# An output norm's inverse root, by a power or by a guess and Newton steps, and the hand-written orders of five queues

## The chip, the cores and the metric

The kernel runs on the 8 cores of one Trainium2 chip. Every core does the same program on its own four sequences, and no core talks to another. The metric is the device time in microseconds of the slowest core. A core has five engines that run their own queues of instructions in order: TensorE (PE in the profile, with its weight loads as PEld), VectorE (DVE), ScalarE (ACT), GpSimd (POOL) and SyncE (SP), which here only issues DMAs. They wait for one another by semaphores alone.

## The reference, cut to what matters

The input is `x` of 32 sequences, each 256 tokens of 128 numbers. One layer has three parts:

- `x = x + 0.5 * ffn(layernorm(x))`: a gate picks 2 of 8 experts by token and weighs them; each expert is 128 to 256, SiLU, 256 to 128. The kernel computes all 8 experts and multiplies each by its weight, which is 0 for those not picked.
- `x = x + attn(layernorm(x))`: 16 heads of size 8, each with two query and two key streams (rotary positions, causal). `attn = softmax(s1) - lam * softmax(s2)`, and `out = attn @ v`. Then each head's 8 outputs are normalised: `out * rsqrt(mean(out*out) + 1e-6)`, scaled by a weight, and projected by `Wo`.
- `x = x + 0.5 * ffn(layernorm(x))` again, with the same weights.

The change touches how `rsqrt(mean(out*out) + 1e-6)` is computed: 32 values for each of 128 partitions in each sequence (2 blocks of 128 queries, 16 heads).

## The kernel before, in words

A core has four sequences, numbered 0 to 3, and works on the feed-forward parts in blocks of two sequences: blocks 0 and 1 are the first part (sequences 0, 1 and 2, 3), blocks 2 and 3 the second. Every piece of work is a step with a kind, a number (block or sequence) and a unit. The same name stands in the queue of each engine that has a share in it: `DN 1 3` is a matmul step on PE and an addition on DVE.

- Feed-forward, for block n: `F stats`, `F rstd`, `F shift`, `F normalise` are the layer norm on DVE, POOL, DVE, ACT (lines 364 to 397). `FXT` turns the block on PE, and ACT and DVE split it into a high and a low half. `FG` are the gate's logits, `F exp` (ACT) and `F gate` (DVE, seven parts, lines 697 to 756) choose the experts. `UP n u` is expert u's first layer (six matmuls of 512 columns, then SiLU on ACT), `DN n u` its second (16 matmul passes, then DVE adds four tiles into `xs`, line 767).
- Attention, for sequence s: `LN stats`, `LN rstd`, `LN shift`, `normalise` and `XT` as above; `QK` (two units) and `V` project. `rotate`, `left`, `low` on POOL and `high`, `mid` on ACT make three bf16 parts of the queries and keys, and SP's `stack` steps copy them into `qs` and `kd` by twelve DMAs. `S s u` (12 units) are scores whose maxima DVE takes (line 889). `NM`, `max left`, `max mid`, `max low` turn the maxima and split them in three on PE, ACT, DVE and POOL, and SP stores and loads them (lines 494 to 502) as rows of the queries. Then `T s u` (12 units) are the same scores turned, less their maxima, and ACT takes their exp (line 667). `O s g` (4 units) weighs the values.
- Output norm: `NT` turns the outputs on PE and DVE divides them by the softmax sums (lines 790 to 804). POOL's `streams` adds the two weighted streams and squares (552 to 560), DVE's `ms` sums each head's squares and adds the epsilon (901 to 905), POOL's `rms` raises that to the power -0.5 (564), POOL's `scaled` multiplies (566 to 577). `OT` turns the result, `OP` projects it, and DVE's `OP` adds it to `xs` (908).

Block 2 starts its norm when `OP` of sequences 0 and 1 are done, block 3 when those of 2 and 3 are.

The order of the steps in each queue is written out by hand as text, in `PLANS` at the top of the file; PE's text also decides which of the eight PSUM banks a step gets, round and round, and whose reader it must wait for. PE's order decides most. In these lines of it the scores of sequence 0 stand among the last steps of block 1:

```
UP 1 3, UP 1 4, UP 1 5, UP 1 6, DN 1 0, DN 1 1, S 0 0, S 0 1, S 0 2, DN 1 2, UP 1 7, S 0 3, ...
```

Within a queue nothing overtakes: an engine that waits for a step's input holds up all behind it.

Of the kernel before, what the change touches and what calls it, by code (L numbers as in the profile page):

```python
# [77 lines left out]
FXT 0 0, FG 0 0, UP 0 0, UP 0 1, UP 0 2, DN 0 0, UP 0 3, UP 0 4, UP 0 5, DN 0 1, UP 0 6, UP 0 7, FXT 1 0, DN 0 2, DN 0  # L78
3, DN 0 4, DN 0 5, DN 0 6, DN 0 7, UP 1 0, UP 1 1, UP 1 2, XT 0 0, QK 0 0, QK 0 1, V 0 0, XT 1 0, FG 1 0, QK 1 0, QK 1
1, UP 1 3, UP 1 4, UP 1 5, UP 1 6, DN 1 0, DN 1 1, S 0 0, S 0 1, S 0 2, DN 1 2, UP 1 7, S 0 3, S 0 4, S 0 5, S 0 6, S  # L80
0 7, S 0 8, S 0 9, S 0 10, S 0 11, DN 1 3, DN 1 4, S 1 0, S 1 1, NM 0 0, DN 1 5, DN 1 6, DN 1 7, V 1 0, T 0 0, T 0 1,
T 0 2, S 1 2, T 0 3, S 1 3, T 0 4, S 1 4, T 0 5, S 1 5, S 1 6, S 1 7, O 0 0, S 1 8, O 0 1, S 1 9, T 0 6, T 0 7, S 1
10, S 1 11, T 0 8, XT 2 0, NM 1 0, T 0 9, T 0 10, QK 2 0, QK 2 1, T 0 11, O 0 2, O 0 3, V 2 0, XT 3 0, T 1 0, NT 0 0,
T 1 1, T 1 2, QK 3 0, T 1 3, QK 3 1, T 1 4, T 1 5, O 1 0, T 1 6, T 1 7, O 1 1, S 2 0, S 2 1, T 1 8, T 1 9, S 2 2, S 2
3, T 1 10, T 1 11, S 2 4, S 2 5, S 2 6, S 2 7, S 2 8, OT 0 0, O 1 2, S 2 9, S 2 10, O 1 3, S 2 11, OP 0 0, V 3 0, NM 2
0, NT 1 0, S 3 0, S 3 1, S 3 2, S 3 3, T 2 0, S 3 4, T 2 1, S 3 5, T 2 2, S 3 6, T 2 3, T 2 4, S 3 7, S 3 8, O 2 0, S
3 9, OT 1 0, T 2 5, S 3 10, T 2 6, S 3 11, T 2 7, T 2 8, OP 1 0, NM 3 0, O 2 1, T 2 9, T 2 10, T 2 11, O 2 2, O 2 3,
FXT 2 0, T 3 0, T 3 1, NT 2 0, T 3 2, T 3 3, T 3 4, T 3 5, O 3 0, T 3 6, FG 2 0, T 3 7, T 3 8, O 3 1, T 3 9, T 3 10, O
3 2, T 3 11, UP 2 0, UP 2 1, OT 2 0, O 3 3, UP 2 2, NT 3 0, OP 2 0, UP 2 3, UP 2 4, UP 2 5, DN 2 0, DN 2 1, UP 2 6, DN
2 2, OT 3 0, UP 2 7, OP 3 0, DN 2 3, DN 2 4, DN 2 5, DN 2 6, FXT 3 0, DN 2 7, FG 3 0, UP 3 0, UP 3 1, UP 3 2, UP 3 3,  # L90
UP 3 4, UP 3 5, UP 3 6, UP 3 7, DN 3 0, DN 3 1, DN 3 2, DN 3 3, DN 3 4, DN 3 5, DN 3 6, DN 3 7
# [4 lines left out]
0, DN 0 1, FXT 1 0, DN 0 2, DN 0 3, DN 0 4, DN 0 5, DN 0 6, DN 0 7, LN stats 0 0, LN shift 0 0, LN stats 1 0, LN shift
1 0, XT 0 0, QK 0 0, QK 0 1, XT 1 0, V 0 0, QK 1 0, FG 1 0, QK 1 1, F gate 1 0, F gate 1 1, F gate 1 2, F gate 1 3, F
gate 1 4, F gate 1 5, F gate 1 6, DN 1 0, S 0 0, DN 1 1, S 0 1, S 0 2, DN 1 2, S 0 3, S 0 4, S 0 5, S 0 6, S 0 7, S 0
8, S 0 9, S 0 10, DN 1 3, S 0 11, DN 1 4, max left 0 0, S 1 0, DN 1 5, S 1 1, DN 1 6, lambda 0 0, DN 1 7, V 1 0, LN
stats 2 0, S 1 2, S 1 3, S 1 4, LN shift 2 0, S 1 5, S 1 6, S 1 7, S 1 8, S 1 9, S 1 10, S 1 11, XT 2 0, max left 1 0,  # L100
LN stats 3 0, QK 2 0, LN shift 3 0, QK 2 1, V 2 0, XT 3 0, NT 0 0, QK 3 0, QK 3 1, ms 0 0, S 2 0, S 2 1, S 2 2, S 2 3,
S 2 4, S 2 5, S 2 6, S 2 7, S 2 8, S 2 9, S 2 10, S 2 11, V 3 0, OP 0 0, max left 2 0, NT 1 0, S 3 0, S 3 1, ms 1 0, S
3 2, S 3 3, S 3 4, S 3 5, S 3 6, S 3 7, S 3 8, S 3 9, S 3 10, S 3 11, max left 3 0, OP 1 0, F stats 2 0, F shift 2 0,
FXT 2 0, NT 2 0, ms 2 0, FG 2 0, F gate 2 0, F gate 2 1, F gate 2 2, F gate 2 3, F gate 2 4, F gate 2 5, F gate 2 6,
NT 3 0, OP 2 0, ms 3 0, DN 2 0, DN 2 1, DN 2 2, OP 3 0, F stats 3 0, F shift 3 0, DN 2 3, DN 2 4, DN 2 5, FXT 3 0, DN
# [4 lines left out]
F normalise 0 0, split 0 0, split 0 1, FXT 0 0, split 0 2, split 0 3, split 0 4, F exp 0 0, UP 0 0, UP 0 1, UP 0 2, UP  # L110
0 3, UP 0 4, UP 0 5, set up 0 0, F normalise 1 0, UP 0 6, FXT 1 0, UP 0 7, UP 1 0, normalise 0 0, XT 0 0, UP 1 1, UP 1
2, normalise 1 0, XT 1 0, high 0 0, high 0 1, mid 0 0, mid 0 1, F exp 1 0, UP 1 3, UP 1 4, UP 1 5, UP 1 6, high 1 0,
UP 1 7, high 1 1, mid 1 0, mid 1 1, NM 0 0, max mid 0 0, lambda 0 0, T 0 0, T 0 1, T 0 2, T 0 3, T 0 4, T 0 5,
normalise 2 0, O 0 0, O 0 1, T 0 6, T 0 7, T 0 8, XT 2 0, NM 1 0, max mid 1 0, T 0 9, T 0 10, T 0 11, high 2 0,
normalise 3 0, O 0 2, O 0 3, high 2 1, XT 3 0, T 1 0, mid 2 0, T 1 1, mid 2 1, T 1 2, T 1 3, T 1 4, T 1 5, T 1 6, O 1
0, T 1 7, O 1 1, T 1 8, T 1 9, T 1 10, high 3 0, T 1 11, high 3 1, mid 3 0, mid 3 1, OT 0 0, O 1 2, O 1 3, NM 2 0, max
mid 2 0, T 2 0, T 2 1, T 2 2, T 2 3, T 2 4, O 2 0, OT 1 0, T 2 5, T 2 6, T 2 7, NM 3 0, T 2 8, max mid 3 0, O 2 1, T 2
9, T 2 10, T 2 11, F normalise 2 0, O 2 2, O 2 3, FXT 2 0, T 3 0, T 3 1, T 3 2, T 3 3, T 3 4, T 3 5, O 3 0, T 3 6, T 3
7, T 3 8, O 3 1, T 3 9, T 3 10, F exp 2 0, O 3 2, T 3 11, UP 2 0, OT 2 0, O 3 3, UP 2 1, UP 2 2, UP 2 3, UP 2 4, UP 2
# [1008 lines left out]
```

## Time and profile before

| | |
|---|---|
| median of 3 runs | 243.14 us (242.48 to 244.11) |
| the profiled execution's own time | 243.87 us |
| its span, first to last instruction of the slowest core (core 3) | 242.2 us |
| spans of the eight cores | 238.1 to 242.2 us |
| busy on core 3: PE, DVE, ACT, POOL | 208.9, 159.7, 125.2, 83.1 us |

Times in the views are in microseconds from the start of core 3's span. An engine's busy time counts from an instruction's start to its end, and matmuls overlap at their ends, so the starts of successive matmuls tell a step's price better than their lengths. The granted clock is the share of full speed that TensorE got in a stretch. In a timeline a bracket at the end of a line gives the time that the engine was idle before the instruction, and what ended it.

### The profile page before, as it was taken

The page shows a single profiled execution, that of the slowest core. Times are in us where ns is not written, and L with a number is a line of the kernel's source. Part 1 is how long each engine was busy: PE and PEld are TensorE (multiplying, and loading weights), DVE is VectorE, ACT ScalarE, POOL GpSimd, SP SyncE. Part 2 cuts the span into 40 slices and gives each one's busy share as a digit, 9 for nine tenths or more (in the row PEclk, how much of TensorE's full clock was granted, in tenths as well). Part 3 has the DMA queues.
Part 4 walks back from the last instruction along what each step waited for, and adds up shares of the span by engine and source line. Part 5 has one row for each costly group of instructions (what it writes and reads, how often), then busy time and mean ns, then how long its engine had stood idle before and what let it go on. Part 6 is the DMA issues. An engine that isn't in the chain of part 4 may idle for free.

```text
span 242.2 us, 6047 instructions; the slowest of 8 cores (238.1 to 242.2 us)
## 1 busy us (share of the span) xinstructions
PE 208.9 (86%) x2352; PEld 174.8 (72%) x2352; DVE 159.7 (66%) x488; ACT 125.2 (52%) x176; POOL 83.1 (34%) x87
## 2 busy tenths in 40 slices
PE   0299989889996897889998793997899999999993
...
GB/s 88 245 253 45 37 23 28 6 3 195 70 65 111 88 1 18 3 0 14 141 155 3 135 150 16 3 3 18 5 0 4 0 3 0 0 43 3 1 3 43
DMA packets 13456, 12.23 MB, mean 50 GB/s; under 512 B 1782, under 2 KB 12104, under 8 KB 13384
## 3 DMA queue, kind: packets, MB, share of 16 engines
...
q14 instruction: 9, 0.07, 0.1%
...
## 4 chain that ended last, share of the span: by engine, by line
PE 49%; DVE 16%; issue 12%; DMA 9%; SPq 7%; POOL 4%; ACT 2%; DVEq 0%; POOLq 0%; ACTq 0%
PE psum_ps L922 43%; DVE nmax_sb L889 10%; DMA prob_sb<-lk 5%; PE psum_ps L1015 4%; DVE xs_sb L767 3%; DMA qs_sb<-max_rows 2%; POOL rrms_sb L564 2%; SPq L417 2%; PE psum_ps L926 2%; SPq L429 2%; DMA max_rows<-nmax_t_sb 2%; DVE turned_sb L869 1%; ACT prob_sb L667 1%; SPq L431 1%; ACT f_xn_sb L395 1%
## 5 line engine op out<-in xcount | busy, mean ns | idle before, releaser
L922 PE MATMUL psum_ps<-w_sb,h_sb 128*128 128x128 f32 x512 | 61.6, 282 | 0.3 <-DVE nmax_sb L889 0.3
L922 PEld LDWEIGHTS psum_ps<-w_sb,h_sb 128*128 128x128 f32 x512 | 60.8, 198 | 1.3 <-DVE nmax_sb L889 0.6
L889 DVE TENSOR_REDUCE nmax_sb<-psum_ps 128x4 f32<-128x1024 f32 (+1 forms) x48 | 55.8, 1215 | 4.4 <-PE psum_ps L922 4.2
L667 ACT ACTIVATE prob_sb<-psum_ps 128x1024 f32<-128x1024 f32 x48 | 46.9, 1024 | 14.5 <-PE psum_ps L922 14.4
L659 ACT ACTIVATE h_sb<-psum_ps 128x1024 f32<-128x1024 f32 x32 | 32.6, 1025 | 36.6 <-PE psum_ps L922 36.4
L767 DVE SCALAR_TENSOR_TENSOR xs_sb<-psum_ps,comb_sb,xs_sb 128x128 f32<-128x128 f32 x128 | 35.9, 342 | 14.2 <-PE psum_ps L922 13.6
L922 PE MATMUL psum_ps<-f_xt_high_sb,w_high_sb 128*128 128x512 f32 x64 | 27.0, 422 | 0.0
L922 PE MATMUL psum_ps<-f_xt_low_sb,w_high_sb 128*128 128x512 f32 x64 | 26.0, 406 | 0.0
L922 PE MATMUL psum_ps<-f_xt_high_sb,w_low_sb 128*128 128x512 f32 x64 | 25.8, 402 | 0.0
L1015 PE MATMUL psum_ps<-prob_sb,v_sb 128*32 128x128 f32 (+1 forms) x512 | 23.9, 329 | 1.5 <-issue 0.8
L922 PE MATMUL psum_ps<-qs_sb,kd_sb 64*128 64x256 bf16 (+1 forms) x256 | 18.8, 251 | 6.7 <-DMA qs_sb<-max_rows 5.5
L922 PE MATMUL psum_ps<-kd_sb,qs_sb 64*128 64x128 bf16 (+1 forms) x256 | 19.4, 252 | 5.8 <-DVE nmax_sb L889 3.9
L564 POOL TENSOR_TENSOR rrms_sb<-ms_eps_sb,minus_halves_sb 128x32 f32<-128x32 f32 x4 | 21.8, 5438 | 3.6 <-DVE ms_eps_sb L905 3.6
L1015 PEld LDWEIGHTS psum_ps<-prob_sb,v_sb 128*32 128x32 f32 x512 | 14.5, 109 | 9.5 <-issue 2.4
L922 PEld LDWEIGHTS psum_ps<-kd_sb,qs_sb 64*128 64x128 bf16 x256 | 9.0, 96 | 11.5 <-DVE nmax_sb L889 6.0
L869 DVE SCALAR_TENSOR_TENSOR turned_sb<-psum_ps,bqk_sb,rope_sb 128x256 f32<-128x256 f32 x32 | 13.2, 476 | 6.0 <-PE psum_ps L922 6.0
L922 PEld LDWEIGHTS psum_ps<-qs_sb,kd_sb 64*128 64x128 bf16 x256 | 8.9, 96 | 11.2 <-issue 4.3
L922 PE MATMUL psum_ps<-hide_t_sb,eye_sb 64*128 64x128 bf16 (+1 forms) x192 | 15.6, 240 | 0.0
L922 PE MATMUL psum_ps<-hide_sb,eye_sb 64*128 64x128 bf16 (+1 forms) x192 | 15.6, 241 | 0.0
L605 POOL TENSOR_TENSOR nmax_t_sb<-nmax_left_sb,nmax_t_sb 32x256 bf16<-32x256 f32 x4 | 2.6, 660 | 35.8 <-ACT nmax_t_sb L692 35.8
L922 PEld LDWEIGHTS psum_ps<-f_xt_high_sb,w_low_sb 128*128 128x128 f32 x64 | 12.4, 194 | 3.1
L922 PEld LDWEIGHTS psum_ps<-f_xt_high_sb,w_high_sb 128*128 128x128 f32 x64 | 12.5, 195 | 2.9 <-issue 0.4
...
## 6 DMA issues: line engine op xcount, KB each, us to landing
...
```

What stands on the lines that cost most here:

```text
L417: sp.dma_start(raw[:, at], a[name][:, at]).then_inc(w_in[first + k], 16)
L429: sp.dma_start(dst, a[name]).then_inc(weights_in, 16)
L564: nc.gpsimd.tensor_tensor(rrms[:], ms_eps[:], minus_halves[:], ALU.pow).then_inc(rrms_ready, 1)
L605: nc.gpsimd.tensor_tensor(nmax_t[:, 2], nmax_left[:], nmax_t[:, 1], ALU.subtract).then_inc(max_low, 1)
L659: nc.scalar.activation(h[:, m % NH].rearrange("p k t -> p (k t)"), got, ACT.Silu).then_inc(silu_ready, 1)
L667: nc.scalar.activation(prob[:, u % NP], got, ACT.Exp, scale=SCALE).then_inc(prob_ready, 1)
L767: last = nc.vector.scalar_tensor_tensor(out=x[:, t], in0=got[:, t * D:(t + 1) * D], scalar=comb[:, n % NCOMB, t, e:e + 1], in1=x[:, t], op ...
L869: last = nc.vector.scalar_tensor_tensor(out=turned[:, u, n, c * S:(c + 1) * S], in0=got[:, (2 * n + c) * S:(2 * n + c + 1) * S], scalar=bq ...
L889: nc.vector.tensor_reduce(nmax[:, b, :, h0:h0 + 512 // width], got.rearrange("p (s h k) -> p s h k", s=2, k=width), AX.X, ALU.max, negate= ...
L922: return nc.tensor.matmul(out, lhs, rhs, start=start, stop=stop)
L926: last = nc.tensor.transpose(buf[:, t * P:(t + 1) * P], source(t), ident[:])
L1015: last = nc.tensor.matmul(buf[2 * VC * i:2 * VC * (i + 1), b * P:S], v[:, k, b, pair, j:j + 2].rearrange("p a c -> p (a c)"), p, start=(j ...
```

## The change

The power on POOL goes. DVE's `ms` step computes, beside the mean square with its epsilon, minus half of it, and a first guess of the inverse root: the bits of the float as an integer, shifted right by one, taken from a constant. POOL's `rms` step then makes three Newton steps of four instructions each, every one of them waiting for the one before.

```
 GUESS = 0x5f3759df
 NEWTON = 3
...
 def rms(s):
     wait(pool, norm_step, NORM * (s + 1))
-    nc.gpsimd.tensor_tensor(rrms[:], ms_eps[:], minus_halves[:], ALU.pow).then_inc(rrms_ready, 1)
+    for n in range(NEWTON):
+        done = 4 * (NEWTON * s + n)
+        wait(pool, root_step, done)
+        nc.gpsimd.tensor_tensor(root_t[:], rrms[:], rrms[:], ALU.mult).then_inc(root_step, 1)
+        pool.wait_ge(root_step, done + 1)
+        nc.gpsimd.tensor_tensor(root_t[:], root_t[:], minus_half_ms[:], ALU.mult).then_inc(root_step, 1)
+        pool.wait_ge(root_step, done + 2)
+        nc.gpsimd.tensor_scalar(root_t[:], root_t[:], 1.5, None, ALU.add).then_inc(root_step, 1)
+        pool.wait_ge(root_step, done + 3)
+        nc.gpsimd.tensor_tensor(rrms[:], root_t[:], rrms[:], ALU.mult).then_inc(root_step, 1)
...
 elif kind == "ms":
...
-    nc.vector.tensor_scalar(ms_eps[:], ms[:], 1.0 / HD, RMS_EPS, ALU.mult, ALU.add).then_inc(norm_step, 1)
+    nc.vector.tensor_scalar(minus_half_ms[:], ms[:], -0.5 / HD, -0.5 * RMS_EPS, ALU.mult, ALU.add)
+    nc.vector.tensor_scalar(ms_eps[:], ms[:], 1.0 / HD, RMS_EPS, ALU.mult, ALU.add).then_inc(ms_ready, 1)
+    dve.wait_ge(ms_ready, 3 * i + 2)
+    nc.vector.tensor_scalar(half_bits[:], ms_eps[:].bitcast(I32), 1, None, ALU.logical_shift_right).then_inc(ms_ready, 1)
+    dve.wait_ge(ms_ready, 3 * i + 3)
+    nc.vector.tensor_scalar(rrms[:].bitcast(I32), half_bits[:], -1.0, float(GUESS), ALU.mult, ALU.add).then_inc(norm_step, 1)
```

The texts of `PLANS` are replaced for all five queues. The steps are the same; their places differ. What the prediction speaks of:

- Start. ACT: `F normalise 0, split 0 0` becomes `split 0 0, F normalise 0`. DVE: `FXT 0` comes ahead of `split 0 1`.
- PE, block 1 and the scores of sequence 0:

```
-XT 0 0, QK 0 0, QK 0 1, V 0 0, XT 1 0, FG 1 0, QK 1 0, QK 1 1, UP 1 3, UP 1 4, UP 1 5, UP 1 6, DN 1 0, DN 1 1,
-S 0 0, S 0 1, S 0 2, DN 1 2, UP 1 7, S 0 3, ... S 0 11, DN 1 3, DN 1 4, S 1 0, S 1 1, NM 0 0, DN 1 5, DN 1 6, DN 1 7, V 1 0, T 0 0
+UP 0 7, FG 1 0, DN 0 7, UP 1 0, UP 1 1, UP 1 2, UP 1 3, XT 0 0, UP 1 4, QK 0 0, QK 0 1, V 0 0, XT 1 0, DN 1 0, DN 1 1, QK 1 0, DN 1 2,
+QK 1 1, DN 1 3, DN 1 4, S 0 0, ... S 0 3, UP 1 5, S 0 4, ... S 0 7, UP 1 6, S 0 8, UP 1 7, S 0 9, S 0 10, S 0 11, DN 1 5, NM 0 0,
+S 1 0, S 1 1, V 1 0, S 1 2, S 1 3, S 1 4, DN 1 6, DN 1 7, T 0 0
```

- DVE: `lambda` moves from between the additions of `DN 1 6` and `DN 1 7` to after that of `DN 0 6`. `NT 1`, `ms 1` and `OP 0` move from among the maxima of sequences 2 and 3 to after `S 3 11` (`S 3 11, NT 1 0, max left 3 0, OP 0 0, ms 1 0, OP 1 0, F stats 2 0`).
- ACT: `NM 1 0, T 0 6, T 0 7, max mid 1 0`, where `max mid 1 0` stood right behind `NM 1 0`. The block of `F normalise 2`, `FXT 2` moves from ahead of `T 3 0` to around `T 3 6`; `OT 1 0` moves from among the `T 2` to behind `T 3 1`.
- PE: `FXT 2 0` moves from ahead of `T 3 0` to behind `O 3 1`; `OT 1 0` stands behind `T 3 1`, `OP 1 0` and `O 2 3` behind `T 3 2`; `OT 2 0` stands right behind `UP 2 0`, where it stood behind `UP 2 1`.
- POOL: `rms 0 0` moves from ahead of `rotate 3 1` to between `low 3 0` and `low 3 1`; `max low 3 0` comes ahead of `streams 1 0`.
- SP: only the entries `store 0 0` and `store 1 0` move, and these issue nothing (line 503).

## Rows read from the trace of the kernel before

**Rows 1.** The page's busy tenths in 40 slices of 6.06 us, PE's line.
```profile
PE   0299989889996897889998793997899999999993
```

**Rows 2.** The page's chain that ended last, by line.
```profile
PE psum_ps L922 43%; DVE nmax_sb L889 10%; DMA prob_sb<-lk 5%; PE psum_ps L1015 4%; DVE xs_sb L767 3%; DMA qs_sb<-max_rows 2%; POOL rrms_sb L564 2%; SPq L417 2%; PE psum_ps L926 2%; SPq L429 2%; DMA max_rows<-nmax_t_sb 2%; DVE turned_sb L869 1%; ACT prob_sb L667 1%; SPq L431 1%; ACT f_xn_sb L395 1%
```

**Rows 3.** Windows, core 3: busy PE, PEld, DVE, ACT, POOL; granted clock; DMA.
```profile
54.00:60.00 6.00, 6.00 (x33) 5.63 (x32) 3.64 (x11) 4.48 (x6) 6.00 (x6) 0.72 0.64 177
...
78.00:84.00 6.00, 5.04 (x33) 4.36 (x33) 4.62 (x5) 0.00 (x0) 0.00 (x0) 0.53 0.40 113
...
144.00:150.00 6.00, 2.12 (x48) 1.59 (x48) 5.89 (x9) 0.32 (x1) 3.24 (x4) 1.00 0.06 16
```

**Rows 4.** POOL's groups by shape: count, busy us, mean ns, idle before.
```profile
L564 POOL TENSOR_TENSOR rrms_sb<-ms_eps_sb,minus_halves_sb 128x32 f32<-128x32 f32 x4 | 21.8, 5438 | 3.6 <-DVE ms_eps_sb L905 3.6
L595 POOL TENSOR_TENSOR qk_sb<-turned_sb 128x512 f32<-128x512 f32 x8 | 10.2, 1280 | 7.1 <-DVE turned_sb L869 7.1
...
L576 POOL TENSOR_TENSOR o_sb<-xs_sb,bo_sb 128x256 f32<-128x256 f32 x4 | 2.9, 730 | 0.3
...
L381 POOL TENSOR_TENSOR a_rstd_sb<-a_var_eps_sb,a_minus_half_sb 128x2 f32<-128x2 f32 x4 | 2.8, 702 | 20.0 <-DVE a_var_eps_sb L375 19.9
...
L514 POOL MEMSET minus_halves_sb<- 128x32 f32 x1 | 0.1, 124 | 0.0
```

**Rows 5.** ACT's timeline at the start: start, length, instruction, idle before.
```profile
7.04 1.65 ACT L395 ACTIVATE f_xn_sb<-xs_sb,f_shift_sb,f_rstd_sb 128x128 f32<-128x128 f32 x4 [4.96 <-DVE f_shift_sb L387]
8.87 0.21 ACT L624 ACTIVATE gate_ws_sb<-gate_w_sb 128x8 fp32r<-128x8 f32 x1 [0.18 <-DMA gate_b_sb<-gate_b]
```

**Rows 6.** PE's timeline: FXT 1, six DN, XT 0, QK 0, QK 1, UP 2 0.
```profile
31.12 0.63 PE L926 MATMUL psum_ps<-ident_sb,f_xn_sb 128*128 128x128 f32 x4 [1.15 <-ACT f_xn_sb L395]
31.59 10.88 PE L922 MATMUL psum_ps<-w_sb,h_sb 128*128 128x128 f32 x96
...
46.76 0.41 PE L926 MATMUL psum_ps<-ident_sb,a_xn_sb 128*128 128x128 f32 x2
48.15 0.36 PE L922 MATMUL psum_ps<-xt_high_sb,wqk_high_sb 128*128 128x256 f32 x1 [0.98 <-issue]
...
53.68 0.36 PE L922 MATMUL psum_ps<-xt_high_sb,wqk_high_sb 128*128 128x256 f32 x1 [0.76 <-DVE xt_low_sb L859]
...
181.70 0.50 PE L922 MATMUL psum_ps<-f_xt_high_sb,w_high_sb 128*128 128x512 f32 x1
```

**Rows 7.** DVE's timeline: S 0 0, max left 0, lambda, DN 1 7, S 2, NT 1, ms 1, max left 3.
```profile
68.03 1.22 DVE L889 TENSOR_REDUCE nmax_sb<-psum_ps 128x8 f32<-128x1024 f32 x1 [1.02 <-PE psum_ps L922]
...
88.29 0.41 DVE L896 TENSOR_TENSOR nmax_left_sb<-psum_ps,nmax_t_sb 32x256 f32<-32x256 f32 x1 [0.59 <-ACT nmax_t_sb L689]
...
92.96 0.47 DVE L774 TENSOR_TENSOR o_w_sb<-prob_sb 128x128 f32<-128x128 f32 x2
...
94.27 1.12 DVE L767 SCALAR_TENSOR_TENSOR xs_sb<-psum_ps,comb_sb,xs_sb 128x128 f32<-128x128 f32 x4
...
128.82 13.67 DVE L889 TENSOR_REDUCE nmax_sb<-psum_ps 128x8 f32<-128x1024 f32 x12 [2.06 <-PE psum_ps L922]
...
144.01 0.56 DVE L797 RECIPROCAL rsum_sb<-psum_ps 128x64 f32<-128x64 f32 x1
...
145.78 2.35 DVE L889 TENSOR_REDUCE nmax_sb<-psum_ps 128x8 f32<-128x1024 f32 x2
148.05 0.41 DVE L902 TENSOR_REDUCE ms_sb<-o_sq_sb 128x32 f32<-128x256 f32 x1
148.49 0.18 DVE L905 TENSOR_SCALAR ms_eps_sb<-ms_sb 128x32 f32<-128x32 f32 x1
...
162.31 0.41 DVE L896 TENSOR_TENSOR nmax_left_sb<-psum_ps,nmax_t_sb 32x256 f32<-32x256 f32 x1 [0.97 <-ACT nmax_t_sb L689]
```

**Rows 8.** ACT's timeline: F normalise 2, and six exps from T 3 0 on.
```profile
166.51 1.64 ACT L395 ACTIVATE f_xn_sb<-xs_sb,f_shift_sb,f_rstd_sb 128x128 f32<-128x128 f32 x4
...
169.85 5.68 ACT L667 ACTIVATE prob_sb<-psum_ps 128x1024 f32<-128x1024 f32 x6 [0.29 <-PE psum_ps L922]
```

More of the change, by code:

```diff
@@ L67 @@
 NORM = 4
+GUESS = 0x5f3759df
+NEWTON = 3
 GROUPS = 4
@@ L77 @@
     "PE": """
[L78 to L91, printed above, removed]
+FXT 0 0, FG 0 0, UP 0 0, UP 0 1, UP 0 2, UP 0 3, DN 0 0, UP 0 4, UP 0 5, UP 0 6, DN 0 1, DN 0 2, DN 0 3, DN 0 4, DN 0
@@ L96 @@
[L96 to L105, printed above, removed]
+masks 0 0, F stats 0 0, F shift 0 0, split 0 0, FXT 0 0, split 0 1, split 0 2, split 0 3, split 0 4, FG 0 0, F gate 0
```

84 lines of the change are left out of this document (56 added, 28 removed).

## The prediction, made before the kernel was run

> **What bounds the kernel now.** I read the page's slices first. PE's line stands at nine tenths or more in almost every slice from the thirtieth on (180 us), so the last 58 us are TensorE's work alone and end later or earlier only as much as `UP 2 0` starts later or earlier, 181.70 [rows 1, 6]. What there is to win lies before that: the fives, sevens and threes of the same line around slices 12, 13 and 24. The chain of waits names what holds PE there: DVE's maxima carry 10% of the span, the `max_rows` DMAs 4%, the power on POOL 2% [rows 2]. The windows show the stretches: from 144 to 150 PE is busy for 2.12 of 6 us while DVE has 5.89; from 78 to 84 and from 54 to 60 the granted clock is 0.53 and 0.72, so TensorE spends part of them at 1.2 instead of 2.4 GHz [rows 3]. So the kernel is PE, then the maxima of sequences 0 and 1 on DVE, then the exps of ACT, then the maxima of 2 and 3, then ACT, then PE. The power costs little as such. It counts where something else stands behind it on POOL, or waits for sequence 1's output.
>
> **The Newton chain.** One power takes 5.44 us [rows 4]; DVE's `ms` before it has a sum and one small operation of 0.18 [rows 7]. The change adds three small DVE operations per sequence, two of them in the chain, 0.5 with their waits by that row. The twelve POOL instructions have no row. From below: a memset of 128x32 takes 0.12 [rows 4]. From above: the powers on 2 and on 32 columns, 702 and 5438 ns, leave 0.39 at no columns [rows 4], if that fixed part were every operation's. Additions on 512 and 256 columns, 1.28 and 0.73, drawn down to 32 give 0.25 [rows 4]. I take 0.19, between memset and this extrapolation, because they are plain arithmetic and not a power, and estimate 0.07 for each wait: 12 x 0.26 = 3.1, with ends of 2.0 (12 x 0.17) and 5.5 (12 x 0.46). The chain is shorter by 5.4 - 3.1 - 0.5 = 1.8; the ends are +2.9 and -0.6.
>
> The row shows that POOL's time on 256 columns is mostly columns. The Trainium skill, GPSIMD Engine Reference, section 4.1 (Engine selection), says to leave elementwise work to VectorE, as GpSimd is about twice as slow on two inputs. By that a step would be twice DVE's 0.18 and 0.07, or 0.43, the chain 5.2 and no gain would be left; this is near the slower rival below.
>
> **The orders, as a lead.** I walk the new order by anchors on core 3 and count how much earlier each comes than before.
>
> Start. `split 0 0` needs the gate's bias, whose DMA ended ACT's wait at 8.87, 0.18 after ACT had come free [rows 5]. Now `F normalise 0` (1.65, before at 7.04) stands behind it and starts at 9.0: lead -2.0, and all of PE's first work with it. DVE's `FXT 0` ahead of `split 0 1` gives back too little to count.
>
> To `S 0 0`. PE's waits of 1.15, 0.98 and 0.76 have work in front of them in the new order: +2.9 [rows 6]. The low clock from 54 to 60 cost 6 x 0.28 = 1.7 [rows 3]; it came behind those waits, so I take it away too: +1.7. Three DN of block 1 come ahead of `S 0 0`, 10.7 / 6 = 1.8 each, and two UP go behind it, 1.4 each (three between 42.3 and 46.7) [rows 6]: -2.5. `DN 0 7` now waits for `UP 0 7`'s SiLU, -0.3 by estimate. DVE's `lambda` waits for ACT, with `FG 1`, `DN 0 7` and `LN stats 0` queued behind; four UP on PE (5.6) hide that, and without them it would cost some 0.6. On DVE the addition of `DN 1 4` (1.1 [rows 7]) stands ahead, partly in place of the 1.02 that DVE waited. Lead at `S 0 0` on DVE: -0.9 (68.9, before 68.03 [rows 7]).
>
> Maxima of sequence 0. Before, 20.3 from `S 0 0` to `max left 0` [rows 7]: twelve maxima at 13.67 / 12 = 1.14, four DN additions among them, waits. Now the twelve, and 1.2 for `DN 1 5` and the turning: 14.8, that is +5.5. Against it stands the clock. From 78 to 84 it was at 0.53, nearly the low level throughout [rows 3], after some ten us in which PE mostly fed DVE; the new order feeds DVE in the same way. `UP 1 7` and `DN 1 5` would lie in it, and `NM 0` waits behind them. By doubled durations this costs 1.3 for a short stretch and 2.3 for a long one; I take 1.8. Lead 2.8.
>
> Maxima of sequence 1. `lambda` (1.3, from 92.96 to 94.27) and one DN addition (1.1) have left the stretch [rows 7]: lead 5.2. Then ACT does two exps (0.95 each [rows 8]) between `NM 1` and `max mid 1`, where it did none, -1.8 with its other waits: lead 3.4 at `T 1 0`. The twelve stack DMAs of sequence 2 start behind `T 0 11` and `max low 1` and keep it to `S 2 0`. SP's own order of issues is unchanged.
>
> Maxima of 2 and 3. `NT 1` (144.01 to 145.78, 1.8), `ms 1` (0.5) and `OP 0` (0.4) leave DVE's stretch [rows 7], and with them about 1.2 of gaps. `rms 0` now stands between the two `low` of sequence 3 on POOL; the last stack DMA, and `S 3 0` with it, waits for 3.1 of Newton steps: -0.8 by my walk, nothing with steps at the lower end. Together +3.1: lead 6.5 at `S 3 11`.
>
> Given back. `NT 1` now comes between `S 3 11` and `max left 3`; before, DVE stood idle there for 0.97 [rows 7], so of 1.8 some 1.0 is lost: lead 5.5 at `T 3 0`. Before, `F normalise 2`, two `O` copies and `FXT 2`'s copy ran on ACT ahead of `T 3 0`, from 166.51 to 169.85 [rows 8]. All but one `O`, with `OT 1` added, now stand between `T 3 0` and `UP 2 0`, and ACT paces this stretch: -3.0. `F normalise 2` needs `OP 1`, the end of sequence 1's chain, and comes just in time, with about 1.1 of ACT waits: lead 1.4. `OT 2` stands one step earlier on PE and waits for Newton steps: -0.5. What is left is a lead of 0.9 into PE's last stretch, which is the same work.
>
> The profiled execution took 243.87 with a span of 242.2, 1.7 around it; the sum gives 242.9 for it. The median of the runs is 0.73 below the profiled one; 243.14 - 0.9 = **242.2 us**.
>
> **Rivals.** One, faster: the low clock does not come back under `S 0` (+1.8) and the Newton steps are at their lower end, which frees `S 3 0` and `OT 2` (+1.3): lead 4.0, 239.1. For it speaks that the new order spreads three UP among the maxima, and that the steps are tiny. Against it, the clock fell there before, after the same feeding of DVE.
>
> Two, slower: POOL's small instructions cost their fixed part. At 0.46 a step the Newton chain is 2.4 longer than I take. It stands in three places that have no cover: `rms 0` ahead of `low 3 1` and `S 3 0`; `rms 1` ahead of `OP 1`, `F normalise 2` and thus six exps on ACT; `rms 2` ahead of `OT 2`, which PE now meets early. Up to 7.2 in all, 249.4; the point from which it makes the kernel slower by over 1% is a loss of 3.3, or 0.09 a step, 0.35 in all. Between this and the end I take 247.3. For it: the fixed 0.39 of the powers. Against it: the memset, and an addition's 0.25.
>
> Three, the Newton steps do what they say but change nothing, as the power was hidden and the order alone acts: this is inside the forecast, whose orders bring nearly all of the lead and give nearly all of it back.
>
> **How the numbers follow.** About 1% (2.4 us) can be told from no change. Forecast, 240.8 to 245.0 with the clock's and the chain's smaller errors: 0.46. Faster rival: 0.34. Slower rival: 0.20, with more of the same kind (another wait in the given-back stretch). The range leaves out the lowest 0.07 and the highest 0.13: 238.4 to 246.6.
>
> **What would show it.** Right: `F normalise 0` on ACT starts at about 9 us, behind the bias; `S 3 11` ends 5 to 8 us earlier than before; twelve POOL instructions of 0.15 to 0.25, a chain near 3 us; `UP 2 0` only some 1 to 2 us earlier than 181.70; PE full from there on. Wrong: a clock near 1.0 under the maxima of sequence 0, or no ACT waits around `F normalise 2`, would make it faster; POOL steps above 0.35, or PE idle at `OT 2 0` for more than 2 us, slower. If PE's waits between 30 and 54 come back in other places, my +2.9 is wrong, and the lead at `S 0 0` with it.

## The result, and the profile after

The changed kernel took 245.83 us (median of 10 runs, 245.51 to 247.09), 1.0126 times the kernel before (95% interval 1.0095 to 1.0158): about 3 us slower, where the forecast was 242.2 and 0.9 faster. On a second chip the same pair gave 245.63 us and 1.0071 (1.0039 to 1.0103, run c0). So it is slower by 1.7 to 3.1 us: the time lies inside the range, and the direction was wrong. The kernel before took 242.7 us beside the changed kernel, 244.0 beside the runs e1 to e4 and 243.7 beside c0, c7, e8 and e11 (medians), so times from different ones of these occasions are comparable to about 1 us only. Executions in which some cores ran at a lower granted clock are left out of the medians and ratios; beside the runs e5, e6, e7 and e9 (below) nearly all of the kernel before were of that kind, so those four are compared with the 245.83 and 245.63 of the changed kernel.

The profiled execution took 245.74 us; its slowest core is again core 3, with a span of 244.0. First the page: PE's busy tenths, the granted clock, and the chain of waits by line.

```profile
PE   0189999999979896999988559949998989999993
PEclk9999999999999999999999967985999999999999
PE psum_ps L944 47%; DVE nmax_sb L904 10%; PE psum_ps L1037 6%; PE psum_ps L948 3%; DMA gate_b_sb<-gate_b 3%; DVE xs_sb L782 2%; POOL root_t_sb L577 1%; DMA qs_sb<-max_rows 1%; POOL root_t_sb L575 1%; POOL rrms_sb L579 1%; POOL root_t_sb L573 1%; POOL o_f_sb L588 1%; ACT prob_sb L682 1%; DMA max_rows<-nmax_t_sb 1%; POOL o_sq_sb L583 1%
```

Against [rows 1] the three of slice 24 (counted from 0) has become fives in slices 22 and 23 and a four in 26, with the clock down in 23, 24, 26 and 27; and the last stretch, which was all nines, has eights in slices 30 and 32. In the chain the power's 2% [rows 2] have become four lines of Newton steps at 1% each, and the two lines of `scaled` behind them are there too: sequence 2's and 3's chains are on the path by this view. `DMA gate_b_sb` is new, the start that ACT now spends on the gate's bias.

The windows of core 3 (busy PE, PEld, DVE, ACT, POOL; granted clock; DMA):

```profile
72.00:78.00 6.00, 5.69 (x55) 3.89 (x54) 6.00 (x7) 2.05 (x2) 0.80 (x1) 1.00 0.57 156
78.00:84.00 6.00, 5.04 (x69) 3.81 (x69) 6.00 (x10) 1.55 (x3) 0.00 (x0) 1.00 0.08 24
...
158.00:162.00 4.00, 2.44 (x54) 1.75 (x56) 0.39 (x3) 3.23 (x5) 2.64 (x11) 1.00 0.05 14
162.00:166.00 4.00, 2.23 (x30) 1.28 (x27) 0.00 (x0) 2.47 (x4) 2.52 (x5) 0.63 0.02 4
166.00:170.00 4.00, 4.00 (x44) 2.44 (x38) 0.29 (x1) 1.26 (x2) 0.00 (x0) 0.52 0.00 0
```

From 78 to 84 the granted clock is 1.00, where [rows 3] have 0.53. From 162 on it is down instead, after four us in which PE was busy for 2.44. PE's timeline shows what it waited for (start, length, instruction, idle before): `OT 0`, `T 3 0`, `OT 1`, `O 2 3`, `OP 1`, `OT 2`, `OT 3`.

```profile
136.37 0.41 PE L948 MATMUL psum_ps<-ident_sb,o_f_sb 128*128 128x128 f32 x2 [1.86 <-POOL o_f_sb L588]
...
161.57 0.40 PE L944 MATMUL psum_ps<-qs_sb,kd_sb 64*128 64x256 bf16 x4 [1.56 <-DMA qs_sb<-max_rows]
...
164.18 0.66 PE L948 MATMUL psum_ps<-ident_sb,o_f_sb 128*128 128x128 f32 x2 [1.77 <-ACT prob_sb L682]
...
165.74 2.79 PE L1037 MATMUL psum_ps<-prob_sb,v_sb 128*32 128x256 f32 x32
168.45 1.22 PE L944 MATMUL psum_ps<-wo_sb,of_t_sb 128*128 128x128 f32 x4
...
183.93 0.41 PE L948 MATMUL psum_ps<-ident_sb,o_f_sb 128*128 128x128 f32 x2 [1.42 <-POOL o_f_sb L588]
...
200.09 0.41 PE L948 MATMUL psum_ps<-ident_sb,o_f_sb 128*128 128x128 f32 x2 [0.83 <-POOL o_f_sb L588]
```

PE stands idle at every `OT`: 1.86, 1.77, 1.42 and 0.83 us. The wait at `OT 0` costs little, as DVE's maxima hold that stretch: the stage up to `S 3 0` takes 15.17 us with it and 14.94 without (e4 in the table below). The last two wait for POOL; the one at `OT 1` is put down to ACT. What it really waited for is seen on DVE and POOL, in sequence 1's chain: `ms`, the first and last Newton instructions, and the last multiplication of `scaled`.

```profile
157.30 0.42 DVE L917 TENSOR_REDUCE ms_sb<-o_sq_sb 128x32 f32<-128x256 f32 x1 [2.27 <-POOL o_sq_sb L565]
...
158.28 0.18 DVE L926 TENSOR_SCALAR rrms_sb<-half_bits_sb 128x32 int32<-128x32 int32 x1
158.54 0.24 POOL L573 TENSOR_TENSOR root_t_sb<-rrms_sb 128x32 f32<-128x32 f32 x1 [1.27 <-DVE rrms_sb L926]
158.85 0.25 POOL L575 TENSOR_TENSOR root_t_sb<-root_t_sb,minus_half_ms_sb 128x32 f32<-128x32 f32 x1
...
162.27 0.25 POOL L579 TENSOR_TENSOR rrms_sb<-root_t_sb,rrms_sb 128x32 f32<-128x32 f32 x1
...
163.31 0.72 POOL L588 TENSOR_TENSOR o_f_sb<-o_sq_sb,norm_w_sb 128x256 f32<-128x256 f32 x1
```

The twelve instructions run from 158.54 to 162.52, 3.98 us; `scaled` ends its second multiplication at 164.03, and `OT 1` starts at 164.18. So the chain is what holds `OT 1`. (ACT's exps end at 164.06, just as late; but without the Newton steps `OT 1` follows `T 3 1` at once, in e4, and on three of the eight cores the same wait is put down to POOL's `o_f_sb`.) Behind it `O 2 3` takes 2.79 us in the low clock; an `O` of the same size takes 1.51 at full clock (`O 3 3` in e4's timeline below).

All kernels are compared below by the same stages, each from one PE step's start to the next one's, in us, on the profile's core. The first column is the start of `FXT 0`.

| kernel | `FXT 0` at | to `S 0 0` | to `S 2 0` | to `S 3 0` | to `T 3 0` | to `UP 2 0` | to `DN 3 7` |
|---|---|---|---|---|---|---|---|
| before | 8.83 | 58.54 | 60.80 | 15.93 | 25.20 | 12.40 | 54.53 |
| after | 10.64 | 57.00 | 54.50 | 15.17 | 24.26 | 19.28 | 57.06 |
| e1 new orders, power | 10.73 | 57.49 | 54.58 | 16.69 | 24.64 | 19.01 | 60.45 |
| e2 old orders, steps | 9.02 | 56.52 | 60.94 | 16.72 | 24.52 | 12.39 | 54.45 |
| e3 start put back | 8.69 | 57.48 | 55.57 | 15.18 | 24.62 | 18.71 | 57.07 |
| e4 no steps | 10.47 | 57.41 | 54.24 | 14.94 | 24.85 | 16.48 | 54.45 |
| e5 `OT 1` later | 10.60 | 57.87 | 54.14 | 15.17 | 24.81 | 17.86 | 57.08 |
| e6 `OT 2`, `OT 3` later | 10.57 | 57.71 | 54.32 | 15.25 | 24.65 | 19.27 | 54.46 |
| c7 all three moves | 8.67 | 57.10 | 54.44 | 15.17 | 24.89 | 17.92 | 54.47 |
| e9 `UP 1` late | 10.74 | 57.16 | 62.38 | 15.22 | 24.32 | 18.68 | 57.08 |

The change wins 6.3 us from `S 0 0` to `S 2 0` and loses 6.9 from `T 3 0` to `UP 2 0` and 2.5 in the last stretch, beside 1.8 at the start; the other three stages win 3.2. Together that is the 1.7 by which `DN 3 7` comes later. The medians over the eight cores of the two profiles give the same picture from `S 0 0` on (6.1 won, 6.8 and 2.5 lost). The stage to `S 0 0` is the exception: on core 3 of the kernel before it takes 58.54, on its seven other cores 55.65 to 56.62, and the median there is 0.6 lost and not 1.5 won.

### The profile page after: what moved, and what is told of

Same layout as the page of the kernel before. It is cut to its first block, busy times and chain, and to the rows that moved or that the text cites. A ratio compares the mean times of both kernels' runs of the same rounds, so it can differ in the third digit from the quotient of the medians.

```text
span 244.0 us, 6102 instructions; the slowest of 8 cores (240.9 to 244.0 us)
## 1 busy us (share of the span) xinstructions
PE 208.7 (86%) x2352; PEld 173.4 (71%) x2352; DVE 161.4 (66%) x500; ACT 125.2 (51%) x176; POOL 73.5 (30%) x130
## 3 DMA queue, kind: packets, MB, share of 16 engines
q1 hardware_dynamic: 13428, 11.84, 18.7%
## 4 chain that ended last, share of the span: by engine, by line
PE 57%; DVE 15%; issue 11%; POOL 8%; DMA 5%; ACT 3%; SPq 1%; DVEq 0%; POOLq 0%; ACTq 0%
PE psum_ps L944 47%; DVE nmax_sb L904 10%; PE psum_ps L1037 6%; PE psum_ps L948 3%; DMA gate_b_sb<-gate_b 3%; DVE xs_sb L782 2%; POOL root_t_sb L577 1%; DMA qs_sb<-max_rows 1%; POOL root_t_sb L575 1%; POOL rrms_sb L579 1%; POOL root_t_sb L573 1%; POOL o_f_sb L588 1%; ACT prob_sb L682 1%; DMA max_rows<-nmax_t_sb 1%; POOL o_sq_sb L583 1%
## 5 line engine op out<-in xcount | busy, mean ns | idle before, releaser
L944 PE MATMUL psum_ps<-w_sb,h_sb 128*128 128x128 f32 x512 | 59.7, 275 | 0.4 <-issue 0.4
L944 PEld LDWEIGHTS psum_ps<-w_sb,h_sb 128*128 128x128 f32 x512 | 58.6, 192 | 1.2 <-issue 0.4
L682 ACT ACTIVATE prob_sb<-psum_ps 128x1024 f32<-128x1024 f32 x48 | 46.7, 1023 | 19.5 <-PE psum_ps L944 18.9
L944 PE MATMUL psum_ps<-f_xt_high_sb,w_high_sb 128*128 128x512 f32 x64 | 27.5, 430 | 0.8 <-DVE nmax_sb L904 0.6
L1037 PE MATMUL psum_ps<-prob_sb,v_sb 128*32 128x128 f32 (+1 forms) x512 | 25.2, 341 | 1.0 <-ACT prob_sb L682 0.4
L944 PE MATMUL psum_ps<-qs_sb,kd_sb 64*128 64x256 bf16 (+1 forms) x256 | 19.5, 260 | 5.4 <-DMA qs_sb<-max_rows 3.8
L1037 PEld LDWEIGHTS psum_ps<-prob_sb,v_sb 128*32 128x32 f32 x512 | 15.3, 113 | 9.7 <-issue 2.6
L944 PE MATMUL psum_ps<-hide_t_sb,eye_sb 64*128 64x128 bf16 (+1 forms) x192 | 16.2, 246 | 0.0
L944 PEld LDWEIGHTS psum_ps<-f_xt_low_sb,w_high_sb 128*128 128x128 f32 x64 | 12.6, 197 | 2.4
L387 POOL TENSOR_TENSOR f_rstd_sb<-f_var_eps_sb,f_minus_half_sb 128x4 f32<-128x4 f32 x4 | 4.1, 1029 | 31.9 <-DVE f_var_eps_sb L381 31.9
```

The lines of the kernel that those rows point to most:

```text
L387: nc.gpsimd.tensor_tensor(m.rstd[:], m.var_eps[:], m.minus_half[:], ALU.pow).then_inc(m.rstd_ready, 1)
L682: nc.scalar.activation(prob[:, u % NP], got, ACT.Exp, scale=SCALE).then_inc(prob_ready, 1)
L944: return nc.tensor.matmul(out, lhs, rhs, start=start, stop=stop)
L1037: last = nc.tensor.matmul(buf[2 * VC * i:2 * VC * (i + 1), b * P:S], v[:, k, b, pair, j:j + 2].rearrange("p a c -> p (a c)"), p, start=(j ...
```

## The experiments

My theory A: the new orders bring `OT 1`, `OT 2` and `OT 3` to PE before the Newton chain is done, and a fall of the clock follows the first of these waits. Rival B: the Newton steps themselves cost the time. More rivals stand with the runs.

**e1 and e2: each half of the change alone.**

```
e1:  the code of before            e2:  the code of after
-PLANS = (orders of before)        -PLANS = (orders of after)
+PLANS = (orders of after)         +PLANS = (orders of before)
```

> The new orders with the power kept on POOL. Theory A (the orders lose the time; the Newton chain as such is a small gain): from DVE's root of the mean square to the end of the root, the chain measured about 0.9 us longer with the power (5.44 against 4.0 on POOL, less the 0.5 us of added DVE work), and TensorE waits for that chain at OT 1 (1.77 us), OT 2 (1.42) and OT 3 (0.83); so each of the three waits grows by up to 0.9 us: 246.5 to 248.5 us, slower than the changed kernel. Rival B (the Newton steps cost the time, twelve dependent instructions and three more on DVE): with the power back the kernel falls to the time of before or below it, 241 to 243.5 us.

> The orders of before with the Newton steps. Theory A: the chain is 0.9 us shorter, and in the orders of before only scaled 2 and OT 2 (a wait of about 1 us), and the work behind rms 0 on POOL, can use that: 241.8 to 243.2 us, no slower than before. Rival B: slower than before by 2 us or more, 245 us and above, because the steps hold DVE and POOL.

e1 took 250.78 us, 1.0282 times the kernel before (1.0197 to 1.0366); e2 took 242.33, 0.9957 (0.9921 to 0.9994). B falls in both: in the old orders the kernel with the steps is about 1 us faster by the ratio, and without them the new orders are slower still, by 5.0 to 5.2 us as the times stand and by 3.8 to 5.1 by the ratios to the kernel before. A's direction holds, but e1 lies beyond its 248.5. That the 1 us of e2 comes from the steps is not shown: from `S 2 0` on, where the first chain begins, the stages of e2 and of before add up alike (108.08 and 108.06), and over all eight cores `DN 3 7` starts at 233.93 in e2 and 233.44 before (medians).

Where e1 lost more than I expected is seen on PE at `OT 0` to `OT 3`, and on POOL around `rms 0`.

```profile
138.47 0.66 PE L926 MATMUL psum_ps<-ident_sb,o_f_sb 128*128 128x128 f32 x2 [3.30 <-POOL o_f_sb L573]
...
167.42 0.41 PE L926 MATMUL psum_ps<-ident_sb,o_f_sb 128*128 128x128 f32 x2 [2.46 <-POOL o_f_sb L573]
...
187.11 0.41 PE L926 MATMUL psum_ps<-ident_sb,o_f_sb 128*128 128x128 f32 x2 [2.31 <-POOL o_f_sb L573]
...
205.76 0.41 PE L926 MATMUL psum_ps<-ident_sb,o_f_sb 128*128 128x128 f32 x2 [1.75 <-POOL o_f_sb L573]
```

```profile
130.38 5.43 POOL L564 TENSOR_TENSOR rrms_sb<-ms_eps_sb,minus_halves_sb 128x32 f32<-128x32 f32 x1
135.79 1.14 POOL L602 TENSOR_TENSOR parts_sb<-qk_sb,parts_sb 128x512 bf16<-128x512 f32 x1
```

The waits at `OT 1` to `OT 3` are 0.7 to 0.9 longer each, as A says. The one at `OT 0`, which A did not name, is 1.4 longer (3.30 against 1.86), and `S 3 0`, which follows `OT 0` on PE, comes 1.5 later (stage of 16.69 against 15.17); the power also holds `low 3 1`, which `S 3 0` needs, until 135.79. And the last stretch is 3.4 longer, not 1.8, as the clock fell behind the wait of 2.31. It did so on three of the eight cores; on the others the same wait left it at 1.00, and the stretch is 1.8 longer. Windows of e1, PE alone, first on the profile's core 7 and then on core 0:

```profile
184.00:188.00 4.00, 1.69 (x18) 1.00 0.01 2
188.00:192.00 4.00, 4.00 (x35) 0.57 0.02 4
...
184.00:188.00 4.00, 1.69 (x21) 1.00 0.01 2
188.00:192.00 4.00, 4.00 (x40) 1.00 0.01 4
```

**e3: the start put back.**

```
 ACT
-split 0 0, F normalise 0 0, FXT 0 0, ...
+F normalise 0 0, split 0 0, FXT 0 0, ...
```

> The changed kernel with one step moved: F normalise 0 is again ahead of split 0 0 on ACT. FXT 0 then starts about 1.6 us earlier, as before. Theory A (the start shifts all that follows, since TensorE, then DVE, are full from there on): 1.3 to 1.8 us less than the changed kernel, 244.0 to 244.5. Rival C (the gain is swallowed on the way, by the waits for the exps of the gate, the max_rows transfers or by the clock): 245.3 to 246.0 us.

244.59 us: 1.2 and 1.0 less than the changed kernel in its two measurements, and 2.2 and 0.9 by the ratios to the kernel before (1.0035 against 1.0126 and 1.0071). C falls; A's 1.3 to 1.8 is neither met nor missed within this uncertainty. `FXT 0` starts 2.0 earlier and `S 0 0` 1.5. In the profiled execution most of that is gone again at `S 2 0`: on its core `T 0 0` waited 1.54 for `max_rows`, whose first transfer landed after 3.4 us. In the changed kernel's profile the same transfer landed after 1.5 to 1.6 on every core, and in e3's on the seven others, so this is one late transfer and not the order. PE's timeline at `T 0 0`, and the transfers of `max_rows` from 80 to 95 us:

```profile
90.56 0.39 PE L944 MATMUL psum_ps<-qs_sb,kd_sb 64*128 64x256 bf16 x4 [1.54 <-DMA qs_sb<-max_rows]
```

```profile
DMA to landing us min/median/max: 3.4/3.4/3.4
```

**e4: no Newton steps** (the guess alone is used).

```
-NEWTON = 3
+NEWTON = 0
 def norm_scale(s):
-    wait(pool, root_step, 4 * NEWTON * (s + 1))
+    wait(pool, norm_step, NORM * (s + 1))
```

> The changed kernel without its three Newton steps: the guess from the bits is used as it stands, so this leaves out part of the computation. The chain is 4.0 us shorter at each of its four sequences. Theory A: the waits ahead of OT 1 (1.77 us), OT 2 (1.42) and OT 3 (0.83) go, and with the first of them the fall of the granted clock at 162 to 170 us, which costs about 1.5 to 2: 240.0 to 242.0. Rival D (the clock falls there without the wait too): only 2.2 us for OT 2 and OT 3 and up to 1 for OT 1 are won: 242.6 to 243.6. Rival E (ACT paces that stretch and the waits are hidden behind it): 245 us or more.

240.23 us, 0.9854 (0.9791 to 0.9917): A's range, and D and E fall by their times. The two stages of the loss shrink by 2.8 and 2.6 us, to 16.48 and 54.45. PE at `OT 1`, `O 2 3` and `OT 2`, and the windows:

```profile
162.68 0.44 PE L948 MATMUL psum_ps<-ident_sb,o_f_sb 128*128 128x128 f32 x2
...
163.89 2.79 PE L1037 MATMUL psum_ps<-prob_sb,v_sb 128*32 128x256 f32 x32
...
179.88 0.38 PE L948 MATMUL psum_ps<-ident_sb,o_f_sb 128*128 128x128 f32 x2
180.19 1.51 PE L1037 MATMUL psum_ps<-prob_sb,v_sb 128*32 128x256 f32 x32
```

```profile
162.00:166.00 4.00, 4.00 (x54) 2.39 (x57) 0.00 (x0) 3.13 (x4) 0.00 (x0) 0.65 0.02 4
166.00:170.00 4.00, 3.98 (x64) 3.02 (x60) 1.85 (x10) 2.59 (x4) 0.55 (x1) 0.92 0.00 0
```

No `OT` waits. The clock still falls at 162, as D said, so the wait at `OT 1` need not start it: here the waits ahead of it, with 1.88 for `max_rows` at `T 3 0`, are enough. (So it is on five of e4's cores; on the other three, with 1.42 to 1.57 at `T 3 0`, it stays at 1.00.) But it is back near full in the second window, 0.92 where the changed kernel had 0.52. So the low stretch is longer where PE also waits at `OT 1`; the cores of all runs are set side by side behind e9.

**e5 and e6: the three `OT` later on PE, one part each.**

```
e5 PE
-T 3 0, T 3 1, OT 1 0, T 3 2, O 2 3, OP 1 0, T 3 3
+T 3 0, T 3 1, T 3 2, O 2 3, OT 1 0, OP 1 0, T 3 3
e6 PE
-UP 2 0, OT 2 0, O 3 3, UP 2 1, OP 2 0, UP 2 2, ... DN 2 1, OT 3 0, DN 2 2, OP 3 0, UP 2 7
+UP 2 0, O 3 3, UP 2 1, OT 2 0, UP 2 2, OP 2 0, ... DN 2 1, DN 2 2, OT 3 0, UP 2 7, OP 3 0
e6 ACT
-O 3 2, OT 2 0, UP 2 0, O 3 3
+O 3 2, UP 2 0, O 3 3, OT 2 0
```

> The changed kernel with TensorE's T 3 2 and O 2 3 ahead of OT 1 and OP 1, instead of behind OT 1 (ACT's order as it was). Theory A: TensorE has 2 to 2.5 us of work while sequence 1's Newton chain runs, so the wait of 1.77 us ahead of OT 1 goes, and if the granted clock falls at 162 to 170 us because TensorE went idle there, the fall goes or shortens too: 1.5 to 3.0 us less than the changed kernel, 242.8 to 244.3, a ratio to the kernel before of 1.000 to 1.006. Rival D (what paces this stretch is the chain to OP 1 and F normalise 2, not TensorE): UP 2 0 starts at most 0.5 us earlier, a ratio of 1.011 to 1.014.

> The changed kernel with OT 2 behind UP 2 1, OP 2 behind UP 2 2, OT 3 behind DN 2 2 and OP 3 behind UP 2 7 on TensorE, each one or two steps later, so that the chains of sequences 2 and 3 have work in front of them. Theory A: the waits of 1.42 and 0.83 us go and nothing takes their place, as TensorE is full behind them: 2.0 to 2.3 us less than the changed kernel, a ratio to the kernel before of 1.003 to 1.005. Rival F (the wait comes back at the next step, because ACT or DVE then release a PSUM buffer late): a ratio of 1.009 to 1.014.

e5 took 244.85 us, 0.8 to 1.0 less than the changed kernel: short of A's 1.5. The stage to `UP 2 0` shrinks by more than D's limit of 0.5, so neither holds. The wait is gone, and that stage is 1.4 shorter, half of e4's 2.8:

```profile
164.01 2.79 PE L1037 MATMUL psum_ps<-prob_sb,v_sb 128*32 128x256 f32 x32
166.73 0.51 PE L948 MATMUL psum_ps<-ident_sb,o_f_sb 128*128 128x128 f32 x2
```

`O 2 3` now stands in front of `OT 1`, but in the low clock it takes 2.79 there, more than the chain needed. ACT, whose order I left, stood idle for 2.21 us with `T 3 2`'s exp queued behind `OT 1`'s copy.

e6 took 243.52, 2.1 to 2.3 less: A's size. Both waits are gone and nothing takes their place:

```profile
186.30 0.38 PE L948 MATMUL psum_ps<-ident_sb,o_f_sb 128*128 128x128 f32 x2
...
200.18 0.38 PE L948 MATMUL psum_ps<-ident_sb,o_f_sb 128*128 128x128 f32 x2
```

**e7 and c7: the three moves together; e11: these with the power; e8: with two Newton steps (`NEWTON = 2`).** e7 ran beside e5 and e6; c7 is the same kernel beside c0, the changed kernel as it is.

> The changed kernel with the three moves together: F normalise 0 first on ACT, and OT 1, OT 2 and OT 3 later on TensorE. Theory A (the orders' misses are these three places, and they add): the start gave 2.2 by the two ratios, OT 2 and OT 3 2.2 and OT 1 with the clock 1.5 to 3: 5.5 to 7 us less than the changed kernel, a ratio to the kernel before of 0.984 to 0.990, so faster than both. Rival G (what is won ahead of T 3 0 is swallowed by the chain to F normalise 2): only 3.5 to 4.5 us less, a ratio of 0.994 to 0.998.

> The changed kernel as it is, as the measure for the three others on this chip: 1.010 to 1.016 times the kernel before.

> The changed kernel with the three moves together (F normalise 0 first on ACT; OT 1, OT 2 and OT 3 later on TensorE), beside the changed kernel and the kernel before. By the time of 240.26 us that it had beside e5 and e6: 5 to 6 us less than the changed kernel, a ratio to the kernel before of 0.985 to 0.993, so faster than both.

> The same three moves, with the power kept in place of the Newton steps. Theory A (the power costs 5.5 us more than the steps in the new orders because it stands in uncovered places, not because of its own length): with OT 2 and OT 3 covered, what is left of it is the 0.9 us ahead of OT 1 and the 1.5 to 2 us ahead of low 3 1 and S 3 0: 2 to 3.5 us more than with the steps, 242.3 to 243.8. Rival J (each chain is 0.9 us longer and only one counts): at most 1 us more, 240.8 to 241.3. Rival K (the power holds POOL back elsewhere too): 5 us more, 245 or above.

> The three moves with two Newton steps instead of three: each chain is 1.34 us shorter. Theory A (after the moves only sequence 1's chain is still on the path, through OP 1 and F normalise 2): 0.3 to 1.3 us less than with three steps, 239.0 to 240.0. Rival L (the moves cover all chains): no difference, 240.1 to 240.5.

e7 took 240.26 us and c7 239.99: 5.6 less than the changed kernel both times, so G falls. The moves one by one (e3, e5, e6) gave 3.9 to 4.5 in sum by the times; whether they give more together, or the occasions differ by that much, is not shown. c7 is 0.9792 times the kernel before (0.9725 to 0.9859), below the range I gave, and c0's 1.0071 is below its range too. This kernel beats both. e8 took 239.94, 0.05 less than c7: with the moves the third step's 1.34 us in each chain cost nothing that shows, as L says. (The number itself also lies in A's range, which was set from e7's 240.26.) Of the other two steps this says nothing. e11 took 241.61, 1.6 more than c7, between J and A. Its trace shows the power in two places: the stage to `S 3 0` is 16.70, as in e1, against 15.17 in c7 (`OT 0` waits 3.31, and `low 3 1` starts behind the power at 134.18), and `OT 1` waits 0.64 where in c7 it does not wait.

**e9: the three `UP 1` taken out from among the maxima of sequence 0.**

```
 PE
-S 0 3, UP 1 5, S 0 4, ... S 0 7, UP 1 6, S 0 8, UP 1 7, S 0 9, S 0 10, S 0 11, DN 1 5, NM 0 0, S 1 0, S 1 1
+S 0 3, S 0 4, ... S 0 11, NM 0 0, UP 1 5, UP 1 6, UP 1 7, S 1 0, S 1 1, DN 1 5
```

> The changed kernel with UP 1 5 to UP 1 7 taken out from among the twelve S 0 on TensorE and put behind NM 0, and DN 1 5 behind S 1 1 (ACT and DVE in step). TensorE then only feeds DVE's maxima of sequence 0 for some 14 us. Theory H (the three UP among the maxima are what kept the granted clock up under S 0): the clock falls to about 0.5 somewhere between 74 and 88 us, as before, and the UP run at 2.8 instead of 1.4 us each; with S 1 0 held back behind them this costs 4 to 7 us, 250 to 253. Rival I (the clock has nothing to do with these UP): it stays at 1.00 there, and only the order costs, 2 to 3 us, 248 to 249.

251.92 us, H's range. The windows of e9:

```profile
72.00:78.00 6.00, 2.85 (x48) 1.93 (x48) 6.00 (x7) 0.00 (x0) 1.04 (x1) 1.00 0.57 153
78.00:84.00 6.00, 2.07 (x13) 1.44 (x14) 4.83 (x6) 0.37 (x1) 0.00 (x0) 0.51 0.14 40
84.00:90.00 6.00, 6.00 (x25) 4.49 (x25) 0.19 (x1) 2.57 (x4) 0.67 (x1) 0.64 0.06 15
```

PE is busy for 2.85 us of the first window, against 5.69 with the `UP` in place, and in the second the clock is at 0.51, where it was at 1.00. The stage to `S 2 0` grows from 54.50 to 62.38; the clock's own part of these 7.9 us is not separated from the order's, since the `UP` also stand ahead of `S 1 0` now and `DN 1 5` has moved too. On all eight cores of e9 the clock is low in this stage, and on none of the changed kernel.

**The low clock between `T 3 0` and `UP 2 0`, over all cores.** The eight cores of one execution differ here, so these profiles price the clock by itself. The stage's length in us, grouped by the mean granted clock over it (number of cores in brackets):

| kernels | clock 1.00 | 0.90 to 0.91 | 0.82 to 0.83 |
|---|---|---|---|
| these orders, three steps (changed kernel, c0, e3, e6, e9) | 16.2 to 16.8 (8) | 18.2 to 18.5 (7) | 18.7 to 19.9 (25) |
| no steps (e4) | 14.9 (3) | 16.4 to 16.5 (5) | none |
| `OT 1` later (e5, e7, c7; e8 with two steps) | 16.3 to 16.6 (21) | 17.9 (11) | none |
| these orders, power (e1) | none | 18.9 to 19.4 (3) | 19.9 to 20.2 (5) |
| `OT 1` later, power (e11) | 16.8 to 17.4 (7) | 17.9 (1) | none |
| old orders (before, e2) | 12.4 (16) | none | none |

On core 3 of e3, for one, PE waits 1.70 at `T 3 0` and 1.66 at `OT 1`, much as in the changed kernel, and the clock stays up (windows, PE alone):

```profile
162.00:166.00 4.00, 4.00 (x84) 1.00 0.02 4
166.00:170.00 4.00, 3.98 (x76) 1.00 0.02 4
```

So of the 6.9 lost in this stage, the moved work is 2.5 (14.9 against 12.4), the wait for the chain 1.7 (16.6, the median of the eight, against 14.9), and the low clock the remaining 2.7. The lowest group is found only where `OT 1` waits for the chain; that wait does not bring the clock down on every core.

## Why the prediction was wrong, by its steps

The lead on core 3 at each place, as forecast and as measured (start before less start after):

| place | forecast | measured |
|---|---|---|
| `S 0 0` on DVE | -0.9 | -0.66 |
| `max left 0` | 2.8 | 4.89 |
| end of sequence 1's maxima | 5.2 | 7.66 |
| `T 1 0` | 3.4 | 6.18 |
| `S 3 11` | 6.5 | 8.69 |
| `T 3 0` | 5.5 | 7.73 |
| `UP 2 0` | 1.4 | 0.85 |
| end of PE's last stretch (start of `DN 3 7`) | 0.9 | -1.68 |

- **The start** held: `F normalise 0` starts at 8.87 behind the bias (forecast 9.0), and e3 puts its price in the time at 0.9 to 2.2 us.
- **To `S 0 0`** the term for PE's waits held: the 2.89 of three waits are 0.37 in the new order. But the 1.15 among them and the low clock from 54 to 60 (+1.7) were core 3's alone; on the seven other cores of the kernel before the clock is 1.00 there. The walk took one core's bad stretch for the kernel's.
- **The low clock under `S 0`** (-1.8) failed. I wrote that the new order feeds DVE in the same way as the old. It does not: the rival that I put aside had the reason, the three `UP` among the maxima, and e9 bears it out. The stretch to `max left 0` won 5.55 where 3.7 was forecast, 1.9 in the kernel's favour. That the time lies inside the range is luck in so far: this hid a larger miss in the other direction. The Trainium skill, TensorE: Matmul & The Clock Gate, Part 1 (What's actually happening), says that half rate is the default and that work on the engine releases it; e9 and the changed kernel, 0.51 and 1.00 in the same window, agree.
- **The Newton step** (0.26) was mis-sized: 3.98 / 12 = 0.33. The wait between two instructions was right (0.07 by estimate; 0.07 between the first, which ends at 158.78, and the next, at 158.85, and up to 0.09 behind the others). The duration was not: 0.24 to 0.29, around the 0.25 of the additions drawn down to 32 columns, which I had put aside in favour of a point nearer to the memset. DVE's added 0.5 held (`ms` from 157.30 to 158.46, 1.16, against 0.63 before). So the chain became 0.9 shorter, not 1.8. The Trainium skill, GPSIMD Engine Reference, section 4.1 (Engine selection), has GpSimd at about twice VectorE's time on two inputs; at this size an operation on two inputs takes 0.24 to 0.25 on POOL and 0.19 on DVE (L738 in the changed kernel), 1.3 times, and the chain 4.0 and not the 5.2 worked out from it.
- **From `S 1` to `T 3 0`** the terms held: +2.4, -1.8, +3.1 and -1.0 were forecast, and +2.77, -1.48, +2.51 and -0.96 measured. `S 3 0` waits 0.20 only. (`S 3 11` ends 8.7 earlier, above the 5 to 8 given as a sign of being right, by what the maxima of sequence 0 had won.)
- **From `T 3 0` to `UP 2 0`** (-4.1) failed by 2.8: the measured loss is 6.88. The forecast had 3.0 for the moved work and 1.1 for waits of ACT, and nothing for the clock. Measured, by the table over all cores: 2.5 for the moved work, 1.7 for the wait of `OT 1` for the chain, which stands on PE and not on ACT, and 2.7 for the low clock. The first two add up to 4.2, near the 4.1, but with a part too large and a part too small; the term put at nothing is the whole miss. I had looked at `OP 1` as `F normalise 2`'s input on ACT, and not at what stands behind `OT 1` on PE, nor at what PE's idle time ahead of `T 3 0` and `OT 1` does to the clock. That e4's stage on its profiled core, 16.48, is the forecast 12.40 + 4.1 = 16.5 is chance: 1.6 of it is low clock, and on three of e4's cores it takes 14.9.
- **`OT 2`** (-0.5) failed by 2.0: the stretch that I called "the same work" is 2.5 longer, 1.42 at `OT 2` and 0.83 at `OT 3`, which I had not named; e6 takes 2.6 off it.

The slower rival (247.3, 0.20) had the right kind of mechanism and two of its three places, `rms 1` and `rms 2`. Its step of at least 0.35 is just missed at 0.33, and its first place, `rms 0`, costs 0.2 with the steps; it is the power that costs 1.5 there. The third rival, that the steps change nothing and the order alone acts, falls: in the new orders the steps are worth 3.8 to 5.2 us against the power (e1).

The walk gives -1.68 at the end, and the profiled times differ by 1.87. Most of the rest of the 3 us is the kernel before's profiled execution, which lay 0.73 above its median, as the prediction says.

**What stays open.** Why, behind much the same waits, the clock falls between `T 3 0` and `UP 2 0` on some cores and not on others. What the low clock under `S 0` costs by itself in e9, where the order differs too. And where the 1 us of e2 comes from, as its trace has no place for it.
